# The order of the front of a gated cross-attention and top-2 expert kernel on one core

## What was changed

The values are made one at a time: two between the turns of the first batch, two between its attention tiles, two after its attention, two between the tiles of the second batch; ACT's copies of them are spread in the same way, with the guesses of the roots ahead of the copies of values 4 and 5. DVE measures the next batch's tokens tile by tile behind the residuals in the second and third batch (in the first, ahead of them), and in every batch the new tokens one tile behind; the Newton step of the next root follows the choice of experts. POOL makes all of the first low split, ahead of the first batch's rows, and the weights in the rows of the first three batches, which DVE made. DVE steps two tiles of the last list, where it stepped five. Fewer keep-warm products are run. The input pieces and some buffers have another place in memory, so that the values' inputs live longer, and the second batch's tokens are loaded ahead of their transposed copy.

```diff
-LAST_BY_DVE = 5
+LAST_BY_DVE = 2
...
-BY_DVE = SPLITS // 2
 WARM_FIRST = 36
-WARM_PICK = 36
-WARM_EXPS = 26
+WARM_PICK = 8
+WARM_EXPS = 22
 WARM_TURN = 7
 WARM_TILE = 10
 WARM_GATHER = 44
-WARM_VALUES = 8
...
+        def v_ps(n):
+            return ps[:, (4 if n < 2 else 2) + n % 2, 0:DE]
...
             load_raw(w_experts[0], 0)
+            load_x(1)
             load_xt(1)
-            load_x(1)
...
-            sp.wait_ge(first_split, 2)
+            sp.wait_ge(first_split, 1)
...
-            pool.wait_ge(first_split_hi, PIECES)
-            per = (SPLITS - BY_DVE) // 3
+            def share_rows(b):
+                pool.wait_ge(gated, b + 1)
+                pool.tensor_tensor(rows[b % 2][:, :, D:DE], shares[:],
+                                   w_gated[:].unsqueeze(2).broadcast_to([P, NT, E]), ALU.mult
+                                   ).then_inc(shares_ready, 1)
+            for c in range(SPLITS):
+                pool.wait_ge(first_split_hi, c * SPLIT // PIECE + 1)
+                cols = slice(c * SPLIT, (c + 1) * SPLIT)
+                last = pool.tensor_tensor(w_lo[0][:, cols], w_raw[:, cols], w_hi[0][:, cols].bitcast(F32),
+                                          ALU.subtract)
+            last.then_inc(first_split, 1)
             for b in range(NB):
                 if b > 0:
                     mark_tokens(b - 1)
-                pool.wait_ge(x2_made, NT * (b + 1))
-                if b < 3:
-                    for c in range(BY_DVE + b * per, BY_DVE + (b + 1) * per):
-                        cols = slice(c * SPLIT, (c + 1) * SPLIT)
-                        last = pool.tensor_tensor(w_lo[0][:, cols], w_raw[:, cols], w_hi[0][:, cols].bitcast(F32),
-                                                  ALU.subtract)
-                if b == 2:
-                    last.then_inc(first_split, 1)
+                if b == 1:
+                    pool.wait_ge(v_made, 2 * NB)
+                if b > 0:
+                    share_rows(b - 1)
                 normalise(b)
...
             for a in range(NB):
+                if a > 0:
+                    route_exps(a - 1)
                 router_scores(a, 0)
                 exps(a, 0)
                 exps(a, 1)
                 router_scores(a, 1)
-                if a == 0:
-                    copy_values(0)
                 copy_turned(a, 0)
                 exps(a, 2)
                 copy_turned(a, 1)
                 exps(a, 3)
                 router_scores(a, 2)
+                if a == 0:
+                    copy_value(0)
+                    copy_value(1)
                 copy_turned(a, 2)
                 copy_turned(a, 3)
                 if a == 0:
                     split_first(1)
-                    for b in range(1, NB):
-                        copy_values(b)
-                if a > 0:
-                    route_exps(a - 1)
-                    step_columns(a - 1, range(NT))
+                    copy_value(2)
+                    copy_value(3)
+                else:
+                    step_columns(a - 1, range(NT // 2))
+                    if a == 1:
+                        copy_value(6)
+                    step_columns(a - 1, range(NT // 2, NT))
+                    if a == 1:
+                        copy_value(7)
                 if a + 1 < NB:
                     guess(0, var1, guess1, a + 1)
                 guess(1, var2, guess2, a)
+                if a == 0:
+                    copy_value(4)
+                    copy_value(5)
...
             def weigh_choice(b):
                 dve.wait_ge(route_exped, b + 1)
+                if b > 0:
+                    dve.wait_ge(shares_ready, b)
...
-                step.mark(dve.tensor_scalar(w_gated[:], w_first[:], gate[:, 1:2], None, ALU.mult))
-                step.settle()
-                if b >= 2:
+                ins = dve.tensor_scalar(w_gated[:], w_first[:], gate[:, 1:2], None, ALU.mult)
+                ins.then_inc(gated, 1)
+                dve.wait_ge(gated, b + 1)
+                if b == NB - 1:
                     dve.wait_ge(rows_stored[b % 2], 16 * (b // 2))
-                dve.tensor_tensor(rows[b % 2][:, :, D:DE], shares[:], over_tiles(w_gated[:]), ALU.mult
-                                  ).then_inc(shares_ready, 1)
+                    dve.tensor_tensor(rows[b % 2][:, :, D:DE], shares[:], over_tiles(w_gated[:]), ALU.mult
+                                      ).then_inc(shares_ready, 1)
...
                     dve.wait_ge(gate_made, 1)
-                else:
-                    find_slots(a - 1)
-                    if a + 1 < NB:
-                        dve.wait_ge(x_loaded[a + 1], 16)
-                        measure(0, x_e[a + 1], range(NT))
-                        find_variance(0, var1)
-                scale_attention(a)
-                dve.wait_ge(router_read, NG * (a + 1))
-                done = 0
-                for t in range(NT):
-                    if a == 0:
-                        for c in range(done, BY_DVE * (t + 1) // NT):
-                            last = split_first(c)
-                        done = c + 1
-                    residual(a, t)
-                if a == 0:
-                    last.then_inc(first_split, 1)
                     dve.wait_ge(x_loaded[1], 16)
                     measure(0, x_e[1], range(NT))
                     find_variance(0, var1)
                 else:
+                    find_slots(a - 1)
                     weigh_choice(a - 1)
-                if a > 0 and a + 1 < NB:
+                scale_attention(a)
+                dve.wait_ge(router_read, NG * (a + 1))
+                ahead = 0 < a < NB - 1
+                if ahead:
+                    dve.wait_ge(x_loaded[a + 1], 16)
+                for t in range(NT):
+                    residual(a, t)
+                    if ahead:
+                        measure(0, x_e[a + 1], [t])
+                    if t > 0:
+                        dve.wait_ge(x2_made, NT * a + t)
+                        measure(1, x_e[a], [t - 1])
+                if ahead:
+                    find_variance(0, var1)
+                dve.wait_ge(x2_made, NT * (a + 1))
+                measure(1, x_e[a], [NT - 1])
+                find_variance(1, var2)
+                choose(a)
+                if a + 1 < NB:
                     newton(0, guess1, a + 1, rstd1[(a + 1) % 2]).then_inc(rstd1_ready, 1)
-                dve.wait_ge(x2_made, NT * (a + 1))
-                measure(1, x_e[a], range(NT))
-                find_variance(1, var2)
-                if a == 0:
-                    newton(0, guess1, 1, rstd1[1]).then_inc(rstd1_ready, 1)
-                choose(a)
                 if a > 0:
...
-            def values(b):
-                if b == 0:
-                    keep_warm(WARM_VALUES, o=ps[:, 2, 0:256])
+            def value(n):
+                if n < 2:
                     pe.wait_ge(wvr_read, 1)
                     pe.wait_ge(bias_ready, 1)
-                elif b == 1:
-                    pe.wait_ge(x2_made, NT)
-                for n in range(2 * b, 2 * b + 2):
-                    if n >= OB:
-                        pe.wait_ge(v_ready, n - OB + 1)
-                    for k in range(KC):
-                        pe.matmul(o_ps[n % OB][0:CH], ctx[:, k, n * CH:(n + 1) * CH], wv_e[:, k, :],
-                                  start=k == 0, stop=False)
-                    pe.matmul(o_ps[n % OB][0:CH], one_row[0:1, :], bv_row[0:1, :], start=False, stop=True
-                              ).then_inc(v_made, 1)
+                else:
+                    b = 0 if n < 6 else 1
+                    pe.wait_ge(pt_copied, PAIRS * b + 3 + n % 2)
+                    if n >= 4:
+                        pe.wait_ge(v_ready, n - 1)
+                for k in range(KC):
+                    pe.matmul(v_ps(n)[0:CH], ctx[:, k, n * CH:(n + 1) * CH], wv_e[:, k, :], start=k == 0, stop=False)
+                pe.matmul(v_ps(n)[0:CH], one_row[0:1, :], bv_row[0:1, :], start=False, stop=True).then_inc(v_made, 1)
             def turn_exps(b, i):
                 pe.wait_ge(exped, PAIRS * b + i + 1)
                 n = PAIRS * b + i
                 if n >= 2:
                     pe.wait_ge(pt_copied, n - 1)
+                if i < 2 and 0 < b < 3:
+                    pe.wait_ge(v_ready, 6 if b == 1 else 8)
                 for s in range(2):
                     for c in range(2):
                         last = pe.transpose(t_ps[i % 2][0:CH, s, c, :], sc[b % 2][:, 2 * i + s, c * CH:(c + 1) * CH],
...
             for g in range(NG):
                 scores(0, g)
             router_values()
-            values(0)
             for a in range(NB):
                 for i in range(PAIRS):
                     turn_exps(a, i)
-                    if i in (1, 2):
+                    if a == 0 and i == 1:
+                        value(0)
+                        value(1)
+                    if a > 0 and i in (1, 2):
```

(47 more changed lines are left out.)

## What the kernel has to compute

```python
def attn(hm, text, mask):
    Q, K, V = hm @ Wq + bq, text @ Wk + bk, text @ Wv + bv
    scores = where(mask == 0, -1e9, einsum('bqd,bkd->bqk', Q, K) / sqrt(d))
    return einsum('bqk,bkd->bqd', softmax(scores), V)

def ffn(xt):
    scores = softmax(einsum('td,ed->te', xt, Wr))
    k_scores, k_ids = top_k(scores, 2)
    k_w = k_scores / (k_scores.sum(-1, keepdims=True) + eps)
    combine = sum(one_hot(k_ids, 8) * k_w[..., None], axis=1)
    h = relu(einsum('td,efd->etf', xt, Wg)) * einsum('td,efd->etf', xt, Wu)
    return einsum('te,etd->td', combine, einsum('etf,edf->etd', h, Wd))

x = x + tanh(g_xattn[0]) * attn(layernorm(x), ctx_1024, mask)
x = x + tanh(g_ffn[0]) * ffn(layernorm(x))
```

## Baseline

| what | us |
|---|---|
| median of 3 runs (lowest to highest) | 783.12 (782.62 to 783.47) |
| the profiled execution, its own time | 782.73 |
| its span in the trace | 780.9 |
| PE busy | 742.7 (95%) |
| DVE busy | 480.9 (62%) |
| POOL busy | 401.0 (51%) |
| ACT busy | 343.1 (44%) |

### Profiler output for the unedited kernel

How to read it: one execution, slowest core, us unless ns; L and a number is a source line. 1 busy time by engine, 2 the same in 40 slices (tenths; PEclk the granted TensorE clock), 3 DMA queues, 4 the chain that set the end, 5 groups by cost and what they waited for, 6 DMA issues and landing times.

```text
span 780.9 us, 15599 instructions
## 1 busy us (share of the span) xinstructions
PE 742.7 (95%) x5349; PEld 708.5 (91%) x5349; DVE 480.9 (62%) x1190; ACT 343.1 (44%) x830; POOL 401.0 (51%) x533
## 2 busy tenths in 40 slices
PE   8999898699999999999999999999999999999990
PEld 6767776389999999999999999999999999999990
DVE  5468986935656656656765565665766566566440
ACT  2616336123544535444544454454554455455330
POOL 1018568566654544654645355354664464565453
PEclk9999999789999999999999999999999999999995
DMA  8930324410213413333231121343223424122111
GB/s 316 345 109 2 110 101 172 165 43 22 41 33 96 117 35 72 92 107 103 41 109 35 34 41 30 99 122 110 42 41 109 116 42 116 35 39 38 35 35 20
DMA packets 28015, 65.78 MB, mean 84 GB/s; under 512 B 3552, under 2 KB 21088, under 8 KB 25408
## 3 DMA queue, kind: packets, MB, share of 16 engines
q1 hardware_dynamic: 13280, 44.02, 15.5%
q0 software_dynamic: 13968, 20.68, 15.0%
q10 hardware_dynamic: 720, 0.46, 0.3%
HBM read 47.45 MB, written 17.70 MB: 83 GB/s over the span
## 4 chain that ended last, share of the span: by engine, by line
PE 77%; POOL 3%; DVE 3%; issue 2%; DMA 1%; ACT 0%; POOLq 0%
PE ps L1265 24%; PE ps L1266 24%; PE ps L1267 24%; PE ps L1454 2%; DMA out_padded<-y_sb,add_idx 1%; PE ps L1364 1%; POOL low_hot L507 1%; PE ps L1275 1%; DVE stats L932 1%; POOL rows L497 1%; POOL y_sb L651 0%; POOL out_padded L622 0%; DVE rows L1029 0%; PE ps L1273 0%; DVE sc L957 0%
## 5 line engine op out<-in xcount | busy, mean ns | idle before, releaser
L1265 PE MATMUL ps<-xt_hi,w_hi 128*128 128x384 f32 (+1 forms) x864 | 271.0, 314 | 1.4 <-DVE xt_lo L1224 1.3
L1266 PE MATMUL ps<-xt_lo,w_hi 128*128 128x384 f32 (+1 forms) x864 | 268.0, 310 | 0.0
L1267 PE MATMUL ps<-xt_hi,w_lo 128*128 128x384 f32 (+1 forms) x864 | 267.7, 310 | 0.0
L883 ACT CAST ht_hi<-ht 128x384 fp32r<-128x384 f32 (+1 forms) x216 | 99.8, 462 | 198.0 <-DVE ht L1214 197.9
L1219 DVE TENSOR_TENSOR ht_lo<-ht,ht_hi 128x384 fp32r<-128x384 f32 (+1 forms) x216 | 111.9, 518 | 101.5 <-ACT ht_hi L883 99.7
L1265 PEld LDWEIGHTS ps<-xt_hi,w_hi 128*128 128x128 f32 x864 | 163.2, 189 | 2.6 <-issue 2.1
L1266 PEld LDWEIGHTS ps<-xt_lo,w_hi 128*128 128x128 f32 x864 | 163.2, 189 | 0.0
L1267 PEld LDWEIGHTS ps<-xt_hi,w_lo 128*128 128x128 f32 x864 | 163.0, 189 | 0.0
L1214 DVE SCALAR_TENSOR_TENSOR ht<-ps,u_sb 128x384 f32<-128x384 f32 (+1 forms) x216 | 105.8, 490 | 84.7 <-PE ps L1267 82.8
L1266 PE MATMUL ps<-w_lo,ht_hi 128*128 128x256 f32 x544 | 153.5, 282 | 0.0
L1267 PE MATMUL ps<-w_hi,ht_lo 128*128 128x256 f32 x544 | 153.3, 282 | 0.0
(11 more groups left out here) (211 smaller groups left out, 725.9 us busy)
## 6 DMA issues: line engine op xcount, KB each, us to landing
w_raw<-in_w_experts SPq DMA_DIRECT2D x16, 1536.0 KB, 6.9
rows_dram<-rows SPq DMA_DIRECT2D x4, 1056.0 KB, 4.1
x_e<-in_x SPq DMA_DIRECT2D x4, 1024.0 KB, 14.4
xt<-in_x_t SPq DMA_DIRECT2D x4, 1024.0 KB, 10.2
out_padded<-x_e SPq DMA_DIRECT2D x4, 1024.0 KB, 7.0
block_rows<-rows_dram,gather_idx POOLq DMA_INDIRECT x84
out_padded<-y_sb,add_idx POOLq DMA_INDIRECT x68, 3.8
prep_in<-in_w_small SPq DMA_DIRECT2D x1, 872.0 KB, 4.7
```

Of the source, the lines that this page charges most:

```text
L883: act.copy(ht_hi[c % RING][:, cols], ht[c % 2][:, cols]).then_inc(h_split_hi[c], 1)
L1265: pe.matmul(o, lhs[0], rhs[0], start=first, stop=False)
L1266: pe.matmul(o, lhs[0], rhs[1], start=False, stop=False)
L1267: return pe.matmul(o, lhs[1], rhs[0], start=False, stop=last)
```

## A guess before measuring

The front was taken as a four-round chain mostly set by DVE, the body as bound by TensorE and unchanged. Gains of 14 + 1 + 5 + 3 = 23 us, 22 kept, gave 761 us, range 753 to 769.

## Measured

Run time went down by 3.0%.

The changed kernel takes 759.13 us (median of 4 runs, 759.02 to 759.71), the kernel before 783.13 us (median of 4, 782.62 to 783.47): 24.0 us less, a ratio of 0.9696 with a 95% interval of 0.9679 to 0.9712. The profiled execution took 759.03 us, its span is 757.3 us.

A forecast was written before the change was run, and what follows sets the result against it.

The forecast's parts named there:

- The first round: Front, first of four rounds: second scores at about 47 instead of 60.62, a gain of 14 us.
- an earlier first attention: Front, first round: attention starts some 2 us earlier, without two value copies ahead of the first turned copy.
- The two values between its tiles: First round's attention: two values hidden between attention tiles, helping remove DVE's 7.2 us wait; no price of their own.
- DVE's wait for the guess: First round: DVE idles 7.2 us for the next root's guess, behind ACT's copies of six values; this wait goes.
- The second and third rounds: Front, rounds of 29 us each: the second gains only 1 us, the third 5 us.
- The product held beside GpSimd's splits: Second and third rounds: 2.8 of the 3.06 us in which one DVE product stood beside GpSimd's splits leave the path.
- A residual with two statistics behind it: Second and third rounds: residuals carrying two measurements take about 1.2 us a tile for 0.9, giving back 2 to 3 us.
- The fourth round: End of the front: saves 2.4 us of its measurement and some waiting, 3 us.
- the last shift: End of the fourth round: at 142.63 us before, should come near 120.
- the shorter list: Behind the last shift, with rows, plan, gather and warm products as before: saves at most 1 us.
- the sum of 23: Whole front: gains of 14, 1, 5 and 3 us for the four rounds, of which 22 us were kept.
- The rival that it named: Front: fewer warm products lower TensorE's clock, GpSimd's 24 splits hold DVE in the first round; about 787 us, slower 0.03.

## Looking back

### Why the prediction was right

The main cause: each round of the front was a chain through DVE, with TensorE close behind it, and the change shortened both at once. It took 18.34 - 5.60 = 12.74 us out of DVE's chain in the first round alone, between the last residual and the second scores, where DVE had waited 7.2 us for ScalarE's guess behind six value copies and had measured tokens in two pieces of 2.70 us. In all, the rounds shrank by 13.76, 1.64, 5.24 and 3.62 us, and the time went from 783.13 to 759.13 us. Runs that undo one part show what each carries: with the statistics back in one piece the kernel took 769.16 us (10.0 more), with 36 and 26 keep-warm products again 767.75 (8.6 more), with values and guesses back in their old order 766.45 (7.3 more). The three overlap: together they took 773.18 to 780.51 us, not the sum of 785.1.

- The first round was put at 14 us: 7.2 us of DVE's wait, two measurements of 2.7 us, and some 2 us from an earlier first attention, with second scores near 47 us. It was 13.76, and 47.27, but made up otherwise: 12.74 us behind the last residual, 2.93 us ahead of the attention, less 1.91 us by which the attention grew. The two values between its tiles were not hidden, as the prediction had it; they take TensorE about 1.6 us each there (32.24 to 33.82 and 35.70 to 37.28 us). That the misses cancel is luck.
- That DVE's wait for the guess was the thing to remove was right only together with the rest. In the kernel before, with the guesses moved ahead of the copies and nothing else, the wait vanished and the median was 784.12 us (780.38 to 789.27) beside 783.34; the five runs at the higher clock gained some 3 us of the 7.2, the other five lost 5. TensorE had six values, 62 keep-warm products and the ranking ahead of the next turn, and in the kernel before the last of them ended 0.37 us ahead of it. The change moved values off that stretch and cut the products to 30, so both engines came early.
- The second and third rounds were put at 1 and 5 us: 1.64 and 5.24. The second holds two values between its tiles, and its first turn waits for TensorE; with values and guesses put back it was 3.36 us shorter than in the changed kernel.
- The product held beside GpSimd's splits was put at 2.8 us in two rounds. With GpSimd's splits made early and nothing else changed, the kernel before took 777.75 us beside 783.43, the product 0.22 us for 3.06, and the two rounds shrank by 2.84 and 2.83 us.
- A residual with two statistics behind it was put at 1.2 us a tile: it took 1.06 us.
- The fourth round was put at 3 us and the last shift near 120 us: 3.62 us, and 118.78.
- Behind that shift the shorter list was to save at most 1 us: the stretch became 0.92 us shorter, but 0.61 us of that is not the list's. The 44 keep-warm products ahead of the body, the same number in both kernels, took 6.64 us for 7.25 at a higher clock (after: 0.57 from 132 to 136 us, then 1.00; before: 0.50 from 156 to 160 us, then 0.86 to 164).
- The 1 us held back from the sum of 23 was not needed: 24.0 us was measured, with 0.41 us lost ahead of the first scores and 1.17 us in the body, which the prediction took as unchanged.
- What the prediction left without a price is the smaller number of keep-warm products: it named them as work ahead of the second round's first turn and as a danger to the clock. In the changed kernel the old counts cost 8.6 us, a third of the gain: 3.51, 2.16 and 2.19 us in the second to fourth round, and 1.17 us behind.
- The rival that it named (the clock falls, and GpSimd's 24 splits hold DVE up in the first round) did not come in the rounds. The trace after shows a granted clock of 1.00 from 20 to 124 us, and DVE's four scores took 1.22 us beside GpSimd's first 12 splits, as without them. But the danger was real in neighbours of this kernel, as told below.

So the mechanism was right: what DVE does and waits for between the last residual and the next scores set the rounds, as long as TensorE's work at the same place shrank with it. The idle time of 7.2 us was one of DVE's two longest waits in the rounds (the other, 7.26 us, stood ahead of the first residuals), and by itself it was worth nothing that the median shows.

### What to carry to other kernels

Before a long wait is removed, find the engine that is second latest at the same place: if it is as late, the wait is worth nothing until that engine's work is moved as well. When a chain gets shorter, filler that was sized for the old one (here keep-warm products) stands on the new path and has to be cut in the same change. Statistics that are needed only later go behind the operation whose input they share, tile by tile, where the engine has gaps.

### What the runs showed of the hardware

A two-input product of DVE waited for a whole row of GpSimd instructions, not for one. In the trace of the kernel before it started at 78.84 us and took 3.06 us, up to 81.90, beside this row of POOL (four splits of about 0.7 us):

```profile
79.05 2.77 POOL L521 TENSOR_TENSOR w_lo<-w_raw,w_hi 128x256 fp32r<-128x256 f32 x4
```

With no splits there it took 0.22 us. Residuals and statistics of DVE were not held: eight statistics took 2.70 us beside four splits at 42.43 us, as elsewhere, and residuals 0.49 us each beside twelve splits of the changed kernel. Nor did every GpSimd operation hold a two-input product: beside the one-hot tiles that GpSimd made from 66.63 us on, about 0.8 us each, such a product (at 77.59 us) took 0.22 us. The Trainium skill, page "SBUF — State Buffer", section "SBUF: two separate sides", says that a DVE operation with two SBUF inputs and a GpSimd operation that reads SBUF exclude each other for the whole instruction. The trace agrees that DVE is shut out beside the splits. It differs in that the wait lasted for four instructions in a row, and in that the one-hot tiles, which are made from SBUF inputs too, did not hold the product at 77.59 us.

TensorE's clock fell in the rounds of some of these kernels and not of others. In the changed kernel the windows show it at the full level of 2.4 GHz from 45 to 100 us:

```profile
45.00:100.00 55.00, 53.49 (x375) 43.03 (x374) 46.99 (x241) 28.20 (x97) 36.25 (x54) 1.00 0.29 102
```

With the statistics put back TensorE stood idle for 1.62 us ahead of a turn at 55.88 us, was busy for 2.38 of 4 us, and the clock went to the lower level of 1.2 GHz for part of the next stretch:

```profile
52.00:56.00 4.00, 2.38 (x22) 1.89 (x21) 3.86 (x14) 1.62 (x8) 3.34 (x7) 1.00 0.01 2
56.00:60.00 4.00, 3.85 (x24) 3.10 (x25) 3.72 (x21) 3.91 (x17) 2.18 (x4) 0.71 0.00 0
```

With all three parts put back the mean clock was lower in eight of ten runs (773.18 to 780.51 us in all), and with the guesses alone moved in the kernel before in five of ten (780.38 to 789.27 us). Between the runs at the higher and the lower clock lie some 7 us in both of these kernels; all four runs of the changed kernel have the same mean clock of 0.986.
